# Gate sums made with tokens on the rows and spread by DMA, in the gated stage of a decoder layer

## The edit

The weights and indices are loaded with tokens on the rows (the host hands both inputs over with the last two axes swapped), and VectorE makes each gate as a sum over a row: 32 operations of 128x64 with an accumulated output per chunk, four in each of the first eight units of the chunk before. TensorE transposes the 8 sums of each token in unit 10 (a new item of the plan, so that the bank number is counted anew), ScalarE copies them out, and SP stores them to DRAM and reads each expert's row back onto all 128 rows of gs, which now has a place for every expert. The masks, the matmuls with ones, ScalarE's gate copies and GpSimd's split are gone. The two banks of psG go to psH, which now has four, and projections may run so much further ahead.

```diff
 POOL1 = (1, 2, 4, 5, 7, 8, 11, 12, 13, 14, 15)
-GATED = Plan([[], [], [], ["F oT"], [], [], [], [], [], ["F xT"], [], ["F rt"], [], [], [], ["F cT"]])
-MASKS = 4
+GATED = Plan([[], [], [], ["F oT"], [], [], [], [], [], ["F xT"], ["A gT"], ["F rt"], [], [], [], ["F cT"]])
+HELD = 4
+PICKS = TC * E1
 PIECE = 4
...
-        ones = sb("ones", [P, P], F32R)
-        wts, ids = sb("wts", [P, 2, CW]), sb("ids", [P, 2, CW], I32)
-        whl = sb("whl", [P, 2, CW], F32R)
-        wm = sb("wm", [P, MASKS, CW], F32R)
-        lower = sb("lower", [P, 1])
+        wts, ids = sb("wts", [P, 2, TC, L]), sb("ids", [P, 2, TC, L], I32)
+        picked = sb("picked", [P, TC, L])
+        G = sb("G", [P, TC, E1])
+        GT = sb("GT", [E1, CW])
...
-        gs = sb("gs", [P, 2, CW])
+        gs = sb("gs", [P, E1, CW])
...
-        psH = [ps(f"psH{i}", [P, 512]) for i in range(2)]
-        psG = [ps(f"psG{i}", [P, 512]) for i in range(2)]
+        psH = [ps(f"psH{i}", [P, 512]) for i in range(HELD)]
...
                 for src, dst in ((ctx_w, wts), (itok, ids)):
-                    for half in range(2):
-                        rows = dst[L * half:L * half + L, par].rearrange("k (b s) -> k b s", b=BC)
-                        sp.dma_start(rows, src[bass.ds(BC * c, BC)].rearrange("b k s -> k b s")
-                                     ).then_inc(gates_loaded[par], 16)
+                    tokens = src[bass.ds(BC * c, BC)].rearrange("(t b) s k -> b s t k", b=2)
+                    for b2 in range(2):
+                        sp.dma_start(dst[L * b2:L * b2 + L, par], tokens[b2]).then_inc(gates_loaded[par], 16)
+            def spread_gates(c):
+                m = c + 1
+                b, n = GATED.at(c, "A gT")
+                sp.wait_ge(emptied[b], n)
+                if m >= 1:
+                    for e in range(E1):
+                        sp.wait_ge(spread[e], 16 * m)
+                sp.dma_start(k.gate_rows[:], GT[:]).then_inc(GT_stored, 16)
+                sp.wait_ge(GT_stored, 16 * m + 16)
+                for e in range(E1):
+                    wait(sp, gated, U1 * c + 2 * e + 2)
+                    sp.dma_start(gs[:, e], k.gate_rows[e].partition_broadcast(P)).then_inc(spread[e], 16)
...
-            for pair in range((NCH - 2) // 2):
-                sp.wait_ge(masked, E1 * (2 * pair + 1))
-                load(2 * pair + 2, 0)
-                sp.wait_ge(masked, E1 * (2 * pair + 2))
-                load(2 * pair + 3, 1)
+            for c in range(-1, NCH - 1):
+                if c >= 0 and c + 2 < NCH:
+                    sp.wait_ge(masked, PICKS * (c + 1))
+                    load(c + 2, c % 2)
+                spread_gates(c)
...
         def _(pool):
-            pool.memset(ones[:].bitcast(F32), 1.0).then_inc(consts, 1)
             pool.memset(pr0[:], BIG).then_inc(consts, 1)
-            pool.memset(lower[:], 0.0).then_inc(consts, 1)
-            pool.wait_ge(consts, 3)
-            pool.memset(lower[L:2 * L], 1.0).then_inc(consts, 1)
-            pool.wait_ge(consts, 4)
-            own = Own(pool, own_p)
             def body(c, par, scores, prepare, finish):
-                n = 1 - par
-                if prepare:
-                    pool.wait_ge(gates_loaded[n], 2 * loads_of(c + 1, n))
-                    wait(pool, masked, E1 * c)
-                    own.add(pool.tensor_scalar(whl[:, n], wts[:, n], lower[:, 0:1], None, ALU.mult))
-                    own.settle()
-                    pool.tensor_tensor(whl[:, n], wts[:, n], whl[:, n].bitcast(F32), ALU.subtract
-                                       ).then_inc(split, 1)
                 for u in range(U1):
...
                                            ).then_inc(xl_kept, 1)
-                if own.n:
-                    own.restart()
...
         def _(pe):
-            pe.wait_ge(consts, 2)
             pe.wait_ge(spread_consts, 2)
...
                             last = pe.transpose(bank[:, P * t:P * t + P], oT[:, P * t:P * t + P], ident[:])
+                    elif name == "A gT":
+                        pe.wait_ge(masked, PICKS * (c + 2))
+                        for t in range(TC):
+                            last = pe.transpose(bank[0:E1, P * t:P * t + P], G[:, t], ident[:])
                     elif name == "F xT":
...
                 def project(u):
-                    wait(pe, gated, U1 * c + u - 1)
+                    wait(pe, gated, U1 * c + u - HELD + 1)
                     chunk = bass.ds(c * CW, CW)
-                    bank = psH[u % 2]
+                    bank = psH[u % HELD]
                     pe.matmul(bank[:], Wih[:, u], XTh[:, chunk], start=True, stop=False)
...
                     pe.matmul(bank[:], Wil[:, u], XTh[:, chunk], start=False, stop=True).then_inc(hidden, 1)
-                def spread_gate(u):
-                    e = (u + 1) // 2
-                    g = E1 * c + e
-                    e %= E1
-                    pe.wait_ge(masked, g + 1)
-                    wait(pe, gs_kept, g - 1)
-                    pe.matmul(psG[e % 2][:], ones[:], wm[:, e % MASKS], start=True, stop=True).then_inc(spread, 1)
...
                         project(u)
-                    if u % 2 == 1 and (scores if u < U1 - 1 else prepare):
-                        spread_gate(u)
                     if (scores and u >= LAG1) or (u < LAG1 and finish):
...
-                def keep_gate(u):
-                    g = U1 // 2 * c + (u + 1) // 2
-                    act.wait_ge(spread, g + 1)
-                    wait(act, gated, 2 * g - 2)
-                    act.copy(gs[:, (u + 1) // 2 % 2], psG[(u + 1) // 2 % 2][:]).then_inc(gs_kept, 1)
                 for u in range(U1):
...
                         act.copy(oT[:], psO[prv][:]).then_inc(oT_kept, 1)
-                    if u % 2 == 1 and (scores if u < U1 - 1 else prepare):
-                        keep_gate(u)
                     if u in (7, 8) and finish:
...
                         last.then_inc(x2_made, 1)
+                    if u == 10 and prepare:
+                        wait(act, GT_stored, 16 * (c + 1))
+                        bank, done = copied("A gT")
+                        act.copy(GT[:], bank[0:E1]).then_inc(done, 1)
                     if u == 10 and finish:
...
                     if u % 2 == 0:
-                        dve.wait_ge(gs_kept, U1 // 2 * c + u // 2 + 1)
+                        dve.wait_ge(spread[u // 2], 16 * (c + 1))
                     if u >= 4:
...
                     dve.wait_ge(hidden, g + 1)
-                    stt(hg[:, u % 4], psH[u % 2][:], 0.0, gs[:, u // 2 % 2], ALU.max, ALU.mult).then_inc(gated, 1)
+                    stt(hg[:, u % 4], psH[u % HELD][:], 0.0, gs[:, u // 2], ALU.max, ALU.mult).then_inc(gated, 1)
...
-                    g, own_par = E1 * c + e, par if e < E1 else nxt
-                    e %= E1
                     if e == 0:
-                        dve.wait_ge(split, c + 2)
-                    wait(dve, spread, g - MASKS + 1)
-                    stt(wm[:, e % MASKS], ids[:, own_par], float(e), whl[:, own_par].bitcast(F32),
-                        ALU.is_equal, ALU.mult).then_inc(masked, 1)
+                        dve.wait_ge(gates_loaded[nxt], 2 * loads_of(c + 1, nxt))
+                        if c >= 0:
+                            b, n = GATED.at(c - 1, "A gT")
+                            dve.wait_ge(emptied[b], n)
+                    wait(dve, masked, PICKS * (c + 1) + TC * e)
+                    for t in range(TC):
+                        stt(picked[:, t], ids[:, nxt, t], float(e), wts[:, nxt, t], ALU.is_equal, ALU.mult,
+                            accum_out=G[:, t, e:e + 1]).then_inc(masked, 1)
...
                     at = (u, place)
-                    if place == 2 and u % 2 == 1 and (scores if u < U1 - 4 else prepare):
-                        mask((u + 3) // 2)
+                    if place == 2 and prepare and u < E1:
+                        mask(u)
                     if not finish:
...
     k.X = ctx.enter_context(nc.sbuf_tensor("X", [P, NCH * TC, D], F32))
+    k.gate_rows = nc.dram_tensor("gate_rows", (E1, CW), F32, kind="Internal").ap()
     k.XTh = ctx.enter_context(nc.sbuf_tensor("XTh", [P, NCH * CW], F32R))
...
+    for name in ("ctx_512", "itok_BxS2xS_0_7"):
+        v[name] = v[name].transpose(0, 2, 1)
     v["w_in"] = v.pop("L0_xattn_proj_in").transpose(2, 0, 1).reshape(D, U1, P)
```

More of the change, by code:

```diff
@@ L87, in __init__ @@
         self.items = {"A": [n for n in every if n[0] == "A"], "F": [n for n in every if n[0] == "F"], "AF": every}
-        assert len(every) % 2 == 0
     def at(self, c, name):
         a, f, af = (self.items[i] for i in ("A", "F", "AF"))
-        if isinstance(c, int) and c <= 0:
+        if c <= 0:
             n = (c + 1) * len(a) + a.index(name)
-            return n % 2, n // 2 + 1
-        if isinstance(c, int) and c >= NCH - 1:
+        elif c >= NCH - 1:
             n = 2 * len(a) + len(af) * (NCH - 2) + (c - NCH + 1) * len(f) + f.index(name)
```

(13 more changed lines are left out.)

## The computation

```python
def _L0_xattn_ref(x, weights, ensembles, proj_in, proj_out):
    E = proj_in.shape[0]
    h = jax.nn.relu(jnp.einsum('edi,bsi->bsed', proj_in, x))
    o = jnp.einsum('eid,bsed->bsei', proj_out, h)
    onehot = jax.nn.one_hot(ensembles, E, dtype=x.dtype)
    gate = jnp.einsum('bks,bkse->bse', weights, onehot)      # 64 weights k of each token
    return jnp.einsum('bsei,bse->bsi', o, gate)
...
x = _layernorm(x + _L0_attn_ref(x, ...))
x = _layernorm(x + _L0_xattn_ref(x, ctx_512, itok_BxS2xS_0_7, L0_xattn_proj_in, L0_xattn_proj_out))
x = _layernorm(x + _L0_ffn_ref(x, ...))
```

## Baseline

| | |
|---|---|
| median of three runs | 1462.24 us (1461.79 to 1462.49) |
| profiled execution, own time | 1465.24 us, span 1463.4 us |
| 0 to 560 us (attention, then the gated stage's weights) | PE 447.54, DVE 394.44, ACT 359.98, POOL 84.88 us busy; clock 0.90 |
| 560 to 1080 us (gated stage) | PE 460.29, DVE 437.94, ACT 277.12, POOL 332.25 us busy; clock 0.96 |
| 1080 to 1463.4 us (routed stage) | PE 348.12, DVE 285.72, ACT 205.34, POOL 91.92 us busy; clock 0.95 |

### Profiler output for the unedited kernel

The page is one execution under the profiler, slowest core; times in us unless marked ns, Lnnn a source line. Parts: engine busy times, 40 slices in busy tenths (PEclk is TensorE's granted clock), DMA queues, the critical chain, the costliest instruction groups (busy, mean ns, idle before and its releaser), DMA issues. The chain is left out here.

```text
span 1463.4 us, 27314 instructions
## 1 busy us (share of the span) xinstructions
PE 1255.9 (86%) x9815; PEld 911.6 (62%) x9842; DVE 1118.1 (76%) x2739; ACT 842.4 (58%) x1619; POOL 509.0 (35%) x458
## 2 busy tenths in 40 slices
PE   5888888888888837888898888888866999999996
PEld 2555666666666625666666666666644777777774
DVE  1688777877778737887888888888856888878885
ACT  3677777767777425545555545555544555555554
POOL 3011111111111124766667666567542222222222
PEclk9999999999999657999999999999987999999998
DMA  1000000000000011000000000000001000000001
GB/s 31 10 9 9 9 17 9 9 9 9 16 10 2 2 41 60 15 15 15 15 15 15 19 21 20 15 15 15 1 0 49 8 15 15 8 15 15 15 8 22
DMA packets 55222, 22.75 MB, mean 16 GB/s; under 512 B 35888, under 2 KB 54064, under 8 KB 55088
## 3 DMA queue, kind: packets, MB, share of 16 engines
q1 hardware_dynamic: 55088, 21.01, 5.9%
HBM read 16.80 MB, written 4.19 MB: 14 GB/s over the span
## 5 line engine op out<-in xcount | busy, mean ns | idle before, releaser
L820 POOL TENSOR_TENSOR hl<-hg,hh 128x512 fp32r<-128x512 f32 x176 | 248.0, 1416 | 188.3 <-ACT hh L935 151.0
L935 ACT CAST hh<-hg 128x512 fp32r<-128x512 f32 x256 | 158.6, 620 | 221.4 <-DVE hg L1010 221.3
L1010 DVE SCALAR_TENSOR_TENSOR hg<-psH,gs 128x512 f32<-128x512 f32 x256 | 171.0, 684 | 58.9 <-PE psH L883 56.5
L1302 ACT ACTIVATE sg<-psgate 128x512 f32<-128x512 f32 x144 | 85.8, 596 | 146.1 <-PE psup L1252 146.1
L1353 DVE TENSOR_TENSOR tu<-sg,psup 128x512 f32<-128x512 f32 x128 | 87.9, 686 | 63.7 <-ACT sg L1302 63.7
L1029 DVE SCALAR_TENSOR_TENSOR wm<-ids,whl 128x512 fp32r<-128x512 int32 x128 | 136.4, 1067 | 0.0
L1228 POOL TENSOR_TENSOR hl<-hg,hh 128x512 fp32r<-128x512 f32 x48 | 62.0, 1293 | 202.7 <-ACT hh L1309 202.7
L272 POOL TENSOR_TENSOR rstd<-vare,minus_half 128x4 f32<-128x4 f32 x16 | 16.3, 1018 | 334.2 <-DVE vare L645 334.2
L881 PE MATMUL psH<-XTh,Wih 128*128 128x512 f32 x256 | 114.4, 447 | 20.1 <-DVE hg L1010 19.3
L406 PE MATMUL psP<-ident,PR 128*128 128x128 f32 x512 | 93.1, 310 | 42.6 <-ACT PR L504 42.6
L420 PEld LDWEIGHTS psO<-VB,PT 128*64 128x64 f32 x2048 | 77.3, 142 | 58.7 <-ACT PT L498 30.1
(11 more groups left out here) (215 smaller groups left out, 3250.4 us busy)
## 6 DMA issues: line engine op xcount, KB each, us to landing
xin<-in_x SPq DMA_DIRECT2D x32, 128.0 KB, 2.8
wts<-in_ctx SPq DMA_DIRECT2D x32, 128.0 KB, 3.0
ids<-in_itok_BxS2xS SPq DMA_DIRECT2D x32, 128.0 KB, 3.1
out<-x3s SPq DMA_DIRECT2D x32, 128.0 KB, 2.4
hg<-in_w_in SPq DMA_DIRECT2D x4, 256.0 KB, 4.2
hg<-in_w_out SPq DMA_DIRECT2D x4, 256.0 KB, 4.2
hg<-in_w_up SPq DMA_DIRECT2D x2, 192.0 KB, 3.0
hg<-in_w_down SPq DMA_DIRECT2D x2, 192.0 KB, 3.3
```

Source lines behind the costliest of these rows:

```text
L820: pool.tensor_tensor(hl[:, u % 4], hg[:, u % 4], hh[:, u % 4].bitcast(F32), ALU.subtract).then_inc(lo_made["gpsimd"], 1)
L935: act.copy(hh[:, u % 4], hg[:, u % 4]).then_inc(hi_made, 1)
L1010: stt(hg[:, u % 4], psH[u % 2][:], 0.0, gs[:, u // 2 % 2], ALU.max, ALU.mult).then_inc(gated, 1)
```

## Timing with the edit

Run time went up by 1.8%.

The changed kernel takes 1488.83 us (1487.61 to 1489.32) against 1462.02 us: ratio 1.0182, 95% interval 1.0164 to 1.0199. It is 27 us slower. Its profiled span is 1485.8 us against 1463.4 us.

A forecast was written before the change was run, and what follows sets the result against it. It took TensorE as the gated stage's busiest engine, stopped mostly by VectorE; 65 us off less 34 us added meant 31 us saved from 1462, so 1431 us, range 1407 to 1456.

The forecast's parts named there:

- the 65 us: Gated stage, TensorE: 28 us for removed spreading matmuls, 28 us of mask waits and 9 us of gate waits come off.
- 34 us for what was added: Charges against the saving: crowding 15 us, transposes 8 us, the start some 11 us; the sums themselves little in total.
- 9 us from four banks: Gated stage: 9 us of waits for gates come off, because four banks let projections run ahead.
- The sums take what the masks took, 8.6 us per chunk: VectorE, gated stage: 32 operations of 128x64 per chunk take 8.6 us, just what the masks took.
- The price of 268 ns: VectorE: each 128x64 sum priced at 268 ns, like a three-operand row of that shape.
- The rival of dear accumulation, 0.45 us each: VectorE: sums at 0.45 us take 14 us per chunk, 6 us over the masks; about 1510 us; chance of slower 0.13.
- Crowding costs 15 us: VectorE, first eight units of a chunk: work crowds beside the normalization, charged 1 us per chunk, 15 us.
- The transposes cost 8 us, half a microsecond per chunk: Gated stage: the added transposes cost about half a microsecond per chunk, 8 us.
- The start costs 11 us: Once, before the first gate: sums, copy, store and broadcast cost some 11 us more after what the projections hide.
- The size of the gain: Whole kernel: 65 less 34, so 31 us saved, 1431 us; chance of faster 0.83.

## Review

### Why the prediction was wrong

The main cause of the loss is VectorE's queue: the sums put into it took longer there than the masks had, because GpSimd holds them, and taking matmuls and waits from TensorE gave back almost nothing. The step that failed is the 65 us that were to come off for those matmuls and waits. The kernel before, with its masks but without the matmuls with ones and the gate copies, took 1454.40 us, 6.6 us less than before. With 6.6 us in place of 65, the forecast's own sum, which charged 34 us for what was added, gives 1489 us; measured were 1488.83. That the 34 us fit so well is luck in good part, since they are made of other things than was said.

What was added cost mostly holds. When a VectorE operation with both inputs in SBUF begins inside GpSimd's hl operation (the low part of the gated rows, two inputs of 128x512), it may be held until just behind that one's end: the long sums ended 0.08 us behind it, the long masks 0.55. Of the sums 74 of 512 were held, 67 us beyond their median, against 57 of 128 masks and 49 us; and the router's product, which had come behind a held mask, now takes the hold itself (1037 ns instead of some 212, 11.6 us more in all). With one operand of the sums in PSUM, all sums the same, the kernel took 1438.37 us instead of 1486.45 with the same two projection banks: 48 us less, and 23 us less than before the change. That is the number that shows the holds' part.

VectorE's busy time went from 1118.1 to 1138.5 us, 20.4 more, and the profiled span grew by 22.4 us; but the one is no measure of the other. With the sums spread over sixteen units VectorE was busy 13 us more than in the changed kernel, and the time was 4 us less; with one operand in PSUM it was busy 76 us less, for 48 us (some 12 of the 76 are a small operation of the layer norm, which happened to be held in three chunks there and in fourteen otherwise).

Point by point:

- *65 us come off by taking matmuls and mask waits from TensorE.* This step failed: 6.6 us came off (ratio 0.9949, 0.9931 to 0.9966). TensorE's wait for a mask, mostly 1.64 us once per chunk, was a wait for everything ahead of that mask in VectorE's queue, at that place the router's chain. The next instruction of TensorE that needs VectorE took the wait over: 25.1 us at the masks before, 29.1 us at the transposes of the routing weights without the matmuls with ones, 30.8 us there in the changed kernel. Counting TensorE's freed time beside its waits assumed that TensorE set the pace.
- *Of it, 9 us from four banks.* With two banks the changed kernel took 1486.45 us, one time, against 1488.83 with four: no gain shows.
- *The sums take what the masks took, 8.6 us per chunk.* Near, by luck: with their readouts they kept VectorE busy 150.9 us, 9.4 per chunk, against 136.4 for the masks. The price of 268 ns was the mean of fourteen products of some 212 ns and one of 1053 that was held. Free of holds a sum with its readout takes 0.15 us from start to start, 4.6 us for the 32 of a chunk; most of the rest is holds. Holds had no term in the sum, though the masks' 1070 ns beside a gate's 684 showed them before the change. The rival of dear accumulation, 0.45 us each, was not what happened.
- *Crowding costs 15 us.* Not shown as crowding. With two sums in each of sixteen units the kernel took 1484.91 us: the first half of a chunk became 4 us shorter, the second 4 us longer, and 131 sums were held, 107 us.
- *The transposes cost 8 us, half a microsecond per chunk.* No run took them away alone and no row stood behind the price; in the trace of the changed kernel they are 10.0 us of records, 0.6 per chunk.
- *The start costs 11 us.* Near: the first gate came 5.7 us later and the first gate of the next chunk 8.5 us later. And the transfers did cost nothing after it, as expected: with broadcasts for the first chunk alone the time was 1489.41 us.
- *The size of the gain.* With no sums at all after the first chunk the kernel took 1435.75 us, a chunk 30.7 us, with TensorE still waiting 35.0 us for the router and 24.3 us for the layer norm. The forecast of 1431 us was below that. So the sums as they stand cost 53 us; with one operand in PSUM the kernel came to within 3 us of the time without sums.

The Trainium skill, "SBUF — State Buffer", section "SBUF: two separate sides", says that VectorE and GpSimd share a port pair by an exclusive lock, that a VectorE operation with two SBUF inputs needs it against a GpSimd operation that reads SBUF, and that the later one is blocked for the whole instruction. The traces agree for GpSimd's hl: the long sums end with it (up to 1367 ns instead of a median of 217), and none is long with one input in PSUM (223 ns at most). They don't bear it out for GpSimd's rstd (a power of 128x4 for the layer norm), which reads SBUF too: 42 sums that began 0.43 to 0.73 us into one of its records of 1.01 us lasted 208 to 219 ns. There the measurement decides: not every GpSimd operation that reads SBUF held them.

Of the 22.4 us by which the span grew, 8.5 are lost by the first gate of the second chunk. What stays open is how the other 14 divide between held sums, held product and the rest; these weren't taken away one by one in the changed kernel.

### What to carry to other kernels

When an engine waits at one instruction for another's in-order queue, ask what stands ahead in that queue: taking the waiting instruction away moves the wait to the next one that needs the queue, and here 25.1 us of waits and 128 matmuls were worth 6.6 us. Where large GpSimd operations run beside VectorE operations with both inputs in SBUF, look in the trace for held ones, and try one input in PSUM, if an idle engine can copy it there; here 16 copies of 0.37 us by ScalarE came with 48 us saved. Moving many small operations about need not shorten a queue that holds lengthen: elsewhere in the chunk these met more of them.

### What the runs showed of the hardware that was not expected

A small operation pays for a hold as a large one does: a sum of 0.21 us lasted 1.30 us beside a GpSimd operation, a mask of 0.69 us up to 1.79. With 32 operations per chunk in place of eight, 74 were held instead of 57. Operations with one operand in PSUM were not held: the gates lasted 667 to 694 ns before the change in all 256 records, 74 of which began well inside a GpSimd hl.

Nanoseconds decide who is held. In the changed kernel the sums that began up to 11 ns behind the start of an hl kept their length, and the hl took some 0.1 us longer; those that began 12 ns or more behind it were held. An operation with a single input, in SBUF, can be held too, however small: the layer norm's vare, 128x4, takes 0.16 us alone and took 1.25 us in fourteen chunks of the changed kernel. Here VectorE's line, then GpSimd's:

```profile
814.00 1.25 DVE L1036 TENSOR_SCALAR vare<-mv 128x4 f32<-128x4 f32 x1
```

```profile
813.96 1.26 POOL L814 TENSOR_TENSOR hl<-hg,hh 128x512 fp32r<-128x512 f32 x1 [2.70 <-ACT hh L919]
815.33 1.01 POOL L818 TENSOR_TENSOR rstd<-vare,minus_half 128x4 f32<-128x4 f32 x1
```

An accumulated output is a second record on VectorE, the readout, of 79 ns. The Trainium skill, "VectorE: DVE Perf Modes", section "Two Vector instructions with no wait between them", lists such an operation as two instructions; the trace agrees, and the pair takes 0.15 us from start to start, less than the 0.21 us of the sum's own record.

The 128 broadcasts of 256 KB, with a median of 4.1 us from issue to landing, 30 MB more in all, slowed nothing that shows: without them after the first chunk the time was 1489.41 us, one time.
